# Graph network, two layers: columns addressed by loaded byte places, and one product's factors in PSUM

## The edit

The list of node numbers is turned, once at the start, into two tables in DRAM of byte places (`4 * node + first place`, for the lower and upper 64 partitions), and the loads read these. The node table is declared as bytes at a fixed place, so a column is four bytes whose address is the loaded value itself: the copies move 64x4 bytes in place of 64x1 floats, and no register operation comes between the load and the copy. In layer 1, once a chunk, the factors of four groups are copied to a PSUM bank, and the product with the gathered rows reads them there; the product with the picked rows, which are in PSUM, still reads them from SBUF. `hu`, used in layer 2, now lies in the weights of layer 1, and is filled between the layers.

```diff
+COLUMNS_AT = 16512
+HALF_AT = 1 << 24
...
+    row_tab = nc.dram_tensor("row_tab", (2, *src_rows.shape), I32).ap()
...
+        columns = sb("columns", [P, NP * 4], U8)
+        tabs = columns[:, :].bitcast(F32)
-        tabs = sb("tabs", [P, NP])
-        hu = sb("hu", [P, 2, P])
+        hu = w_st[:, 0:2 * P // D, :].rearrange("p (b k) f -> p b (k f)", b=2)
...
+        side_ps = bank[5][:, W:W + 2 * U * T * 2].rearrange("p (c n s) -> p c n s", c=2, s=2)
...
-        def node_values(eng, t, before, count, of):
+        def node_values(eng, t, before, count, of, first_at):
             start = BY_ENGINE * P - U * of + t.slot * of + before
             for first in range(start, start + count, LOADED):
                 n = min(LOADED, start + count - first)
-                _, nodes_ = nc.values_load_multi_w_load_instructions(
-                    rows_i[0:1, t.place // U, first:first + n], engines=[eng.engine], min_val=0,
-                    max_val=N - 1, skip_runtime_bounds_check_because="they are numbers of nodes")
-                yield from zip(range(first, first + n), nodes_)
+                _, at_ = nc.values_load_multi_w_load_instructions(
+                    rows_i[0:1, t.place // U, first:first + n], engines=[eng.engine], min_val=first_at,
+                    max_val=first_at + 4 * (N - 1), skip_runtime_bounds_check_because="they are places of nodes")
+                yield from ((e, at - first_at) for e, at in zip(range(first, first + n), at_))
+
+        def as_bytes(ap):
+            return ap.bitcast(U8)
...
+            sp.dma_start(row_i, src_rows).then_inc(s_row, 16)
...
+            sp.wait_ge(s_row, 18)
+            for k in range(2):
+                sp.dma_start(row_tab[k], row_at[k]).then_inc(s_rows, 16)
+            sp.wait_ge(s_rows, 32)
...
-                        for e, node in node_values(act, t, 0, ACT_1, ACT_1 + DVE_1):
-                            ins = act.activation(picked[0:D, t.place // U % 2, e:e + 1],
-                                                 tabs[0:D, bass.ds(node, 1)], ACT.Copy)
+                        for e, at_ in node_values(act, t, 0, ACT_1, ACT_1 + DVE_1, COLUMNS_AT):
+                            ins = act.activation(as_bytes(picked[0:D, t.place // U % 2, e:e + 1]),
+                                                 columns[0:D, bass.ds(at_, 4)], ACT.Copy)
...
+            dve.wait_ge(s_row, 16)
+            for to, first_at in zip(row_at, (COLUMNS_AT, HALF_AT + COLUMNS_AT)):
+                dve.tensor_scalar(to, row_i, 4.0, float(first_at), ALU.mult, ALU.add).then_inc(s_row, 1)
...
-            def by_side(t, first, n, rows):
+            def by_side(t, first, n, rows, picked_rows=False):
                 to = apart[:, t.slot % 2, first:first + n, :].rearrange("p t (s f) -> p t s f", s=2)
-                side = sides[:, bass.ds(t.n * T + first, n), :]
+                side = (sides[:, bass.ds(t.n * T + first, n), :] if picked_rows else
+                        side_ps[:, t.place // U % 2, t.slot * T + first:t.slot * T + first + n, :])
...
+                        if t.slot == 0:
+                            dve.tensor_copy(side_ps[:, t.place // U % 2, :, :],
+                                            sides[:, bass.ds(t.n * T, U * T), :]).then_inc(r_side, 1)
...
-                        for e, node in node_values(dve, t, ACT_2, DVE_2, ACT_2 + DVE_2):
-                            ins = dve.tensor_tensor(picked[D:P, t.place // U % 2, e:e + 1],
-                                                    tabs[D:P, bass.ds(node, 1)], zero[D:P, :], ALU.add)
+                        for e, at_ in node_values(dve, t, ACT_2, DVE_2, ACT_2 + DVE_2, HALF_AT + COLUMNS_AT):
+                            ins = dve.tensor_tensor(as_bytes(picked[D:P, t.place // U % 2, e:e + 1]),
+                                                    columns[D:P, bass.ds(at_, 4)], as_bytes(zero[D:P, :]),
+                                                    ALU.add)
...
```

More of the change, by code:

```diff
@@ L9 @@
 I32 = mybir.dt.int32
+U8 = mybir.dt.uint8
 ALU = mybir.AluOpType
@@ L104, in sems @@
             return [sem(f"{name}{i}") for i in range(n)]
-        lists = sb("lists", [P, max(NT, U * BY_ENGINE * P + 256)], I32)
+        columns = sb("columns", [P, NP * 4], U8)
+        tabs = columns[:, :].bitcast(F32)
+        lists = sb("lists", [P, max(NT, U * BY_ENGINE * P, NG * (H + 2) + 256)], I32)
         fits_i = sb("fits_i", [1, 1], I32)
         fits_f = sb("fits_f", [1, 1])
-        tabs = sb("tabs", [P, NP])
         x1u = sb("x1u", [P, NB, 2 * D])
@@ L171, in gnn_kernel @@
         rows_i = lists[D:D1, 0:U * BY_ENGINE * P].rearrange("p (u e) -> p u e", u=U)
-        zero_bf = lists[D:D1, U * BY_ENGINE * P:U * BY_ENGINE * P + 256].bitcast(BF16)
+        zero_bf = lists[32:33, NG * (H + 2):NG * (H + 2) + 256].bitcast(BF16)
         x1u_1 = x1u[:, :, :].rearrange("p b f -> p (b f)")
@@ L196, in gnn_kernel @@
         rel_i = onehot_1[:, 0:NT].bitcast(I32)
+        ROWS = src_rows.shape[0]
+        row_i = onehot_1[0:ROWS, NT:NT + BY_ENGINE * P].bitcast(I32)
+        row_at = [picked[0:ROWS, k, :].bitcast(I32) for k in range(2)]
         qwin = apart_1[:, 0:384].bitcast(BF16).rearrange("p (u f) -> p u f", u=U)
@@ L226, in gnn_kernel @@
         s_base = sem("s_base")
+        s_row = sem("s_row")
+        s_hu = sem("s_hu")
+        s_rows = sem("s_rows")
         s_wps = sem("s_wps")
@@ L245, in gnn_kernel @@
         r_two = sem("r_two")
+        r_side = sem("r_side")
         m_mid = sem("m_mid")
@@ L404, in _, with load_rows @@
                 sp.dma_start(to, of).then_inc(s_w, 16)
-            def load_rows(n, slot, sem_):
-                sp.dma_start(rows_i[0:1, slot, :], src_rows[bass.ds(n, 1), :]).then_inc(sem_[slot], 16)
+            def load_rows(layer, n, slot, sem_):
+                sp.dma_start(rows_i[0:1, slot, :], row_tab[layer, bass.ds(n, 1), :]).then_inc(sem_[slot], 16)
             def store_pq(t):
@@ L420, in _ @@
                 for n in range(1, U + 1):
-                    load_rows(n, n % U, r_rows)
+                    load_rows(0, n, n % U, r_rows)
                 def chunk_step(at):
@@ L428, in chunk_step @@
                             sp.sem_inc(sp_turns, 1)
-                            load_rows(t.n + U, t.slot, r_rows)
+                            load_rows(0, t.n + U, t.slot, r_rows)
                         store_pq(t)
@@ L463, in _ @@
                 for n in range(2):
-                    load_rows(n, n, e_rows)
+                    load_rows(1, n, n, e_rows)
                 def edge_step(at):
@@ L476, in edge_step @@
                             sp.sem_inc(sp_turns, 1)
-                            load_rows(t.round + 2, (t.place // U + 2) % U, e_rows)
+                            load_rows(1, t.round + 2, (t.place // U + 2) % U, e_rows)
                     if t := chunk_of(at(STORE)):
@@ L638, in _ @@
                 pipeline(act, NC, 0, between, 1, peeled=2)
+            act.wait_ge(s_hu, 1)
             with act.If(fits > 0):
@@ L652, in edge_step @@
                             act.sem_inc(act_turns, 1)
-                        for e, node in node_values(act, t, 0, ACT_2, ACT_2 + DVE_2):
-                            ins = act.activation(picked[D:P, t.place // U % 2, e:e + 1],
-                                                 tabs[D:P, bass.ds(node, 1)], ACT.Copy)
+                        for e, at_ in node_values(act, t, 0, ACT_2, ACT_2 + DVE_2, HALF_AT + COLUMNS_AT):
+                            ins = act.activation(as_bytes(picked[D:P, t.place // U % 2, e:e + 1]),
+                                                 columns[D:P, bass.ds(at_, 4)], ACT.Copy)
                         if t.slot == U - 1:
@@ L697, in _ @@
             dve.memset(w_ea[:, :], 0)
-            dve.memset(hu[:, :, :], 0)
             dve.memset(w_fin[:, D:D1], 0)
@@ L701, in _ @@
             dve.wait_ge(s_mean, 1)
-            dve.memset(hu[:, :, D:D1], 1.0)
             dve.memset(w_fin[D:D1, D:D1], 1.0).then_inc(s_zero, 1)
+            dve.wait_ge(s_row, 16)
+            for to, first_at in zip(row_at, (COLUMNS_AT, HALF_AT + COLUMNS_AT)):
+                dve.tensor_scalar(to, row_i, 4.0, float(first_at), ALU.mult, ALU.add).then_inc(s_row, 1)
             dve.wait_ge(s_tb, 16)
@@ L904, in rel_step @@
                             dve.sem_inc(dve_turns, 1)
-                        for e, node in node_values(dve, t, ACT_1, DVE_1, ACT_1 + DVE_1):
-                            ins = dve.tensor_tensor(picked[0:D, t.place // U % 2, e:e + 1],
-                                                    tabs[0:D, bass.ds(node, 1)], zero[0:D, :], ALU.add)
+                        for e, at_ in node_values(dve, t, ACT_1, DVE_1, ACT_1 + DVE_1, COLUMNS_AT):
+                            ins = dve.tensor_tensor(as_bytes(picked[0:D, t.place // U % 2, e:e + 1]),
+                                                    columns[0:D, bass.ds(at_, 4)], as_bytes(zero[0:D, :]),
+                                                    ALU.add)
```

(7 more changed lines are left out.)

## What the kernel has to compute

```python
def layer0(feat, weight, src, dst, etypes):        # 16 relations
    h_src = feat[src]
    msg = zeros
    for r in range(16):
        msg = msg + h_src * (etypes == r)[:, None] @ weight[r]
    return segment_sum(msg, dst, 12500)

def layer1(x, edge_emb, ..., senders, receivers):
    msg_in = concatenate([edge_emb, x[senders], x[receivers]], -1)
    m = silu(msg_in @ W1_msg + b1_msg) @ W2_msg + b2_msg
    mean = segment_mean(m, receivers)
    return silu(concatenate([x, mean], -1) @ W1_upd + b1_upd) @ W2_upd + b2_upd

x = layernorm(x + layer0(x, L0_weight, src, dst, edge_type_16))
x = layernorm(x + layer1(x, edge_attr_64, ..., src, dst))
```

## Baseline

| | |
|---|---|
| time, median of 3 runs | 3858.36 us (3853.91 to 3859.12) |
| profiled execution | 3852.2 us, span 3850.4 us |
| GpSimd (POOL) busy | 2844.6 us, 74% |
| VectorE (DVE) busy | 2647.9 us, 69% |
| TensorE (PE) busy | 2412.4 us, 63% |
| ScalarE (ACT) busy | 2374.8 us, 62% |
| mean granted clock | 0.728 of full speed |

### Profiler output for the unedited kernel

The page is one execution under the profiler, slowest core; times in us unless marked ns, Lnnn a source line. Parts: engine busy times, 40 slices in busy tenths (PEclk is TensorE's granted clock), DMA queues, the critical chain, the costliest instruction groups (busy, mean ns, idle before and its releaser), DMA issues.

```text
span 3850.4 us, 107412 instructions
## 1 busy us (share of the span) xinstructions
PE 2412.4 (63%) x16915; PEld 2001.1 (52%) x16916; DVE 2647.9 (69%) x12422; ACT 2374.8 (62%) x16665; POOL 2844.6 (74%) x2950
## 2 busy tenths in 40 slices
PE   3656666565657565666656666666666666676666
PEld 2444444443445443444455656656666556565566
DVE  7777777777777777777566666666666666666664
ACT  4555555555656555555366766667676767676675
POOL 7777777777777777777667777777777777777775
PEclk9666666666666666667677787787777888777778
DMA  3111111111111111111122222222222222222222
GB/s 94 31 31 32 31 31 30 32 30 32 30 32 30 32 31 31 30 31 31 27 69 59 62 63 63 59 62 62 58 66 58 65 59 64 59 61 61 61 59 47
DMA packets 194141, 182.59 MB, mean 47 GB/s; under 512 B 120681, under 2 KB 120782, under 8 KB 193358
## 3 DMA queue, kind: packets, MB, share of 16 engines
q0 software_dynamic: 93952, 96.39, 13.0%
q1 hardware_dynamic: 99326, 78.45, 7.8%
q10 hardware_dynamic: 144, 0.80, 0.1%
HBM read 164.19 MB, written 11.23 MB: 46 GB/s over the span
## 4 chain that ended last, share of the span: by engine, by line
POOL 38%; issue 26%; DVE 14%; DVEq 8%; ACT 7%; PE 4%; ACTq 2%; DMA 0%; POOLq 0%; SPq 0%
POOL gat L517 38%; DVE picked L1027 7%; DVEq L359 5%; ACT picked L654 4%; DVEq L1032 2%; DVE agg L1047 2%; DVE onehot L368 2%; ACTq L359 2%; PE bank L1209 1%; ACT agg L646 1%; PE bank L1221 1%; ACT L660 1%; PE bank L1223 1%; DVEq L1027 0%; ACTq L654 0%
## 5 line engine op out<-in xcount | busy, mean ns | idle before, releaser
L517 POOL DMA_INDIRECT gat<-p_tab,idx x1467 | 1384.1, 944 | 528.7 <-issue 418.3
L517 POOL DMA_INDIRECT gat<-x_rows,idx x1437 | 1417.5, 986 | 438.0 <-issue 438.0
L609 ACT ACTIVATE picked<-tabs 64x1 f32 x8448 | 894.0, 192 | 505.6 <-issue 504.7
L654 ACT ACTIVATE picked<-tabs 64x1 f32 x6912 | 771.4, 195 | 250.0 <-issue 240.6
L1027 DVE TENSOR_TENSOR picked<-tabs,zero 64x1 f32<-64x1 f32 x5376 | 708.0, 159 | 251.8 <-issue 251.4
L1181 PE MATMUL bank<-onehot,apart 128*128 128x128 f32 x3126 | 644.7, 370 | 0.0
L1181 PEld LDWEIGHTS bank<-onehot,apart 128*128 128x128 f32 x3126 | 550.5, 265 | 131.3 <-issue 131.3
L1101 PE MATMUL bank<-onehot,agg 128*65 128x128 f32 x3126 | 462.7, 311 | 172.2 <-ACT agg L660 172.2
L1116 PE MATMUL bank<-agg,w_st 128*64 128x256 f32 x784 | 277.4, 531 | 426.7 <-DVE agg L932 426.7
L906 DVE TENSOR_TENSOR picked<-tabs,zero 64x1 f32<-64x1 f32 x3840 | 449.8, 153 | 103.6 <-issue 98.5
L1101 PEld LDWEIGHTS bank<-onehot,agg 128*65 128x65 f32 x3126 | 415.2, 162 | 183.7 <-ACT agg L660 183.6
(11 more groups left out here) (142 smaller groups left out, 2608.6 us busy)
## 6 DMA issues: line engine op xcount, KB each, us to landing
agg<-edge_t SPq DMA_DIRECT2D x196, 256.0 KB
gat<-p_tab,idx POOLq DMA_INDIRECT x1467
gat<-x_rows,idx POOLq DMA_INDIRECT x1437
apart<-q_tab SPq DMA_DIRECT2D x196, 48.0 KB
q_tab<-q_st SPq DMA_DIRECT2D x49, 96.0 KB
p_tab<-p_st SPq DMA_DIRECT2D x49, 64.0 KB
tabs<-x_t SPq DMA_DIRECT2D x1, 3125.0 KB, 23.9
new_x<-apart SPq DMA_DIRECT2D x48, 64.0 KB
```

Source lines behind the costliest of these rows:

```text
L517: pool.indirect_dma_start(to, None, table, bass.IndirectOffsetOnAxis(ap=index, axis=0))\
L609: ins = act.activation(picked[0:D, t.place // U % 2, e:e + 1], tabs[0:D, bass.ds(node, 1)], ACT.Copy)
L654: ins = act.activation(picked[D:P, t.place // U % 2, e:e + 1], tabs[D:P, bass.ds(node, 1)], ACT.Copy)
```

## Timing with the edit

The kernel now needs 2.3% less time.

The changed kernel takes 3769.78 us (median of 4 runs, 3765.38 to 3770.14) against 3858.74 us, a ratio of 0.9769 with a 95% interval of 0.9753 to 0.9786. The profiled execution has a span of 3763.5 us.

The account below looks back on a forecast made before the run. The prediction took GpSimd's gathers to set the pace. From 3858 us it took 59 for layer 1 and 46 for layer 2 and added 1 for the start: 3754 us, range 3733 to 3800.

Parts of the forecast that it names:

- the forecast was 59 us: Layer 1: putting the factors in PSUM ends the SBUF-only product's collision with GpSimd's gathers, about 1437 x 0.041 = 59 us less.
- the forecast was 46 us: Layer 2: VectorE gets ahead without the register operation, removing 46 of some 52 us of GpSimd's waits for the index copy.
- the estimate of 0.03 to 0.05 us a column: Layer 2: VectorE's saving per column copy without the register operation, 0.8 to 1.4 us a group of 9.6.
- The start: Start of the kernel: the new address table, two small transfers and two VectorE operations under the first gathers, costs +1 us.
- The feared slower case: Layer 2: four-byte copies cost VectorE 0.05 us more a column and it paces, about 4020 us; slower had chance 0.07.

## Review

### Why the prediction was right on the time and wrong on layer 2

**What happened.** The kernel went from 3858.74 to 3769.78 us, 89 us, for two causes. GpSimd, whose 2904 gathers are the chain that sets the end, lost 62 us of layer 1 in gathers lengthened by a VectorE product with both operands in SBUF. It lost 51 us of layer 2 in waits for an index copy that VectorE issued late. The change removes both. It gives 27 us back, because VectorE's column copies of layer 2, now packed, lengthen the gathers there from a mean of 944 to 963 ns.

**Layer 1: the forecast was 59 us, the trace has 62.** The step was that the product reads two SBUF operands and so collides with the gathers, and that one operand in PSUM ends this. With the factors alone put in PSUM, and nothing else changed, the gathers of layer 1 fell from 986 to 944 ns. With all of the change except that, they rose to 969 ns, and the kernel took 3815.95 us. The timelines agree gather by gather: of those that started 0.1 to 0.9 us after the product did, 102 of 103 took more than 1.0 us in the kernel before, and none of 120 with the factors alone in PSUM. So the mechanism is shown from both sides. The Trainium skill states it on its page SBUF — State Buffer, under Who interferes with whom: a VectorE instruction with two SBUF inputs contends with a GpSimd instruction that reads SBUF. The gather here takes its indices from SBUF (`idx`), and the trace agrees: beside the product of 1.23 us one gather took 1.38 us, and with one operand in PSUM such gathers took 0.94. Not every VectorE instruction with two SBUF inputs did this, though: beside the packed column copies of layer 1 in the changed kernel, which also have two, no gather took more than 0.97 us.

One point was hidden in that step: the 59 us were put down to the factors alone. Alone they gave 41 us in all. Layer 1 then ended 53 us earlier, but VectorE, still with its register operations, could not keep up with the faster gathers: 8.5 us of waits appeared in layer 1, and the gap between the layers grew from 31 to 45 us. Only the cheaper columns made the whole 62 us reach the end.

**Layer 2: the forecast was 46 us, the trace has 23.** This step failed, by half. Its first part held: VectorE paced the layer, and without its register operations it got ahead. All 51 us of waits fell away, and VectorE now waits 463 us for gathers. With VectorE's copies of layer 2 in the old form and ScalarE's in the new, 41 us of waits came back. With ScalarE's register operation put back none did. So it was VectorE, as forecast, for at least 41 of the 51 us. But VectorE gained more than the estimate of 0.03 to 0.05 us a column, 0.8 to 1.4 us a group. In the groups read here the 28 copies went from 4.53 us, with the gap between their two pieces, to 2.44 us. That is 2.1 us a group, and copies in a row stand about 0.075 us apart in place of 0.129.

What the forecast left out is the same collision that it counted for layer 1. The column copy also has two SBUF operands, the column and a zero. In the kernel before, no gather of layer 2 was long, and the forecast gave these copies no such cost in the changed kernel. That they had done no harm was a matter of their spacing. With the register operation put back for VectorE, copies 0.118 us apart and still of four bytes left the gathers at 945 ns. Packed at about 0.075 us they cost 27 us. With the zero alone read from PSUM, copies just as packed left them at 945 ns, and the kernel took 3743.51 us. That is the missing term: +27 us. Why the copies of layer 1, as closely packed and with two SBUF operands too, lengthened no gather is open.

**The small terms.** The start was put at +1 us; one extra wait of 0.5 us in the first 60 us is all the trace has of it on GpSimd. The gap between the layers (+1.5 us) and the stretch after the last gather (-3.8 us) were not in the sum.

**The sum.** 62 + 51 - 27 + 3.8 - 1.5 gives 88 us, near the 86.9 us of the spans; the forecast had 104. The time of 3770 lies in the range of 3733 to 3800 because the one missing term was smaller than the two that were right, and because these two were put 8 us too low together, which hid a part of it. That part is luck. The feared slower case, four-byte copies that cost VectorE more than the register operation did, did not occur. Its price was put too low: it took off 52 us as slack, but these were GpSimd's waits for VectorE. An engine that already sets the pace has no such slack, and without it the same sum gives about 4073 us in place of 4020.

### What to carry to other kernels

When GpSimd's indirect gathers are the pace, look at every VectorE instruction that has two operands in SBUF, also the tiny ones: that they did no harm at one spacing says nothing of a closer one. Not each of them does harm, so look in the timeline for long gathers beside them. A constant operand in PSUM removed the whole effect here. And before an engine is made faster, read what the next engine's slack is: each part of this change alone gave 41 and 45 us, and in layer 1 the faster gathers needed the faster columns to be worth their full time.

### What the runs showed of the hardware

- The gathers that the two-operand product of layer 1 held up were those that started inside it. In the kernel before, the 102 long ones that started 0.1 to 0.9 us after the product did ended 0.81 to 0.84 us after its end, wherever in it they had started; the 115 gathers already under way when a product started kept 0.94 us.
- One register operation before a column copy set the copies' spacing on VectorE, and the spacing was not the same everywhere: 0.129 us with the old copies in layer 2, 0.118 with the operation put back before four-byte copies, about 0.075 with none.
- VectorE's packed copies of layer 1, twenty in 1.57 us with both operands in SBUF, did not lengthen the gathers (mean 944 ns), while those of layer 2, twenty-eight in 2.44 us, did (963 ns). The spacing is the same, (1.57 - 0.15) / 19, about 0.075 us. The number in a row is not the reason either: of the gathers that started 0.1 to 0.9 us after the first copy, 55 of 109 were longer than 1.0 us in layer 2, where sixteen stand in a row, and none of 103 in layer 1. The two layers' copies differ in the partitions too, the lower and the upper 64. Whether that matters was not tried and stays open. Twenty copies of layer 1 in the changed kernel, and the gather that starts beside them:

```profile
700.81 1.57 DVE L937 TENSOR_TENSOR picked<-columns,zero 64x4 uint8<-64x4 uint8 x20
...
701.45 0.94 POOL L540 DMA_INDIRECT gat<-x_rows,idx  x1 [0.30 <-issue]
```
